# Moving three forms of the normed input and one set of weight sums to earlier heads

## What was changed

The three forms of the normed input, four operations of 128x1024 each, are made behind the heads 1, 2 and 3 instead of 5, 6 and 7 (counted from 0). The weight sums of the first pair's first projection are made behind head 6, ahead of that head's form in the old order, instead of behind the loop over the heads. No operation is added or left out, and no buffer changes.

```diff
-FORM_AT = {5: (0, (0, 0), (4, 1)), 6: (1, (0, 0), (0, 1)), 7: (2, (4, 0), (4, 1))}
+FORM_AT = {1: (0, (0, 0), (4, 1)), 2: (1, (0, 0), (0, 1)), 3: (2, (4, 0), (4, 1))}
...
                     E.tensor_tensor_scan(z, gbc[:, h:h + 1].broadcast_to((128, SUB)), z,
                                          sc[:, SUB - 1:SUB] if s else carry[:, h:h + 1],
                                          ALU.mult, ALU.add).then_inc(S["mscan"], 1)
+                if h == H1 - 2:
+                    att_sums(0)
                 if h in FORM_AT:
                     m, x, y = FORM_AT[h]
                     for p in range(4):
                         att_form(two(aforms[m][:, p * NTOK:(p + 1) * NTOK]), p, lnpair(x[0] + p, x[1]),
                                  lnpair(y[0] + p, y[1]), ALU.add)
-            att_sums(0)
             E.wait_ge(S["mq"], 2 * H1)
             E.wait_ge(S["cv"], 3 * NCH)
             E.wait_ge(S["at"], 12)
```

## What the kernel has to compute

```python
h = _layernorm(x)                                  # the normed input
xc = silu(causal_conv(h, conv_w, K=4) + conv_b)
q, k, v = h @ Wq.T, h @ Wk.T, h @ Wv.T             # 16 heads of 128
gate = sigmoid(xc @ gate_w.T + gate_b)
kv = l2norm(k) * v
S_t = gamma * S_{t-1} + kv_t                       # scan over the tokens
y = (gate * S * l2norm(q)) @ Wo.T
x = x + layernorm(y) * ln_w + ln_b
x = x + fwht(silu(layernorm(x) @ W1.T) * (layernorm(x) @ W3.T)) @ W2.T
```

## Baseline

| | |
|---|---|
| time, median of 3 runs | 2143.98 us (2143.45 to 2144.89) |
| the profiled execution, its own time | 2147.29 us |
| span of its slowest core (core 2) | 2145.7 us |
| TensorE (PE) busy | 2079.8 us, 97% of the span |
| VectorE (DVE) busy | 1448.3 us, 67% |
| ScalarE (ACT) busy | 696.7 us, 32% |
| mean granted TensorE clock, core 2 | 0.995 |

### Its profile

How to read it: one execution, slowest core, us unless ns; L and a number is a source line. 1 busy time by engine, 2 the same in 40 slices (tenths; PEclk the granted TensorE clock), 3 DMA queues, 4 the chain that set the end, 5 groups by cost and what they waited for, 6 DMA issues and landing times.

```text
span 2145.7 us, 29086 instructions; the slowest of 8 cores (2135.4 to 2145.7 us)
## 1 busy us (share of the span) xinstructions
PE 2079.8 (97%) x9422; PEld 939.9 (44%) x9614; DVE 1448.3 (67%) x2291; ACT 696.7 (32%) x1106; POOL 179.7 (8%) x344
## 2 busy tenths in 40 slices
PE   5999999989999999999999999999999999999999
PEld 2444444434444444444444444444444444444444
DVE  4768866786666127743888898888888885444442
ACT  3355346645555465421233332223333100000000
POOL 2000000000000100111000000000000000000000
PEclk9999999999999999999999999999999999999999
DMA  9844444434444974789854644444444756555552
GB/s 153 222 70 69 79 70 78 69 59 69 89 81 78 239 133 66 122 132 147 203 114 82 156 88 91 79 83 92 82 79 88 159 111 131 110 111 117 118 118 60
DMA packets 65731, 230.60 MB, mean 107 GB/s; under 512 B 6448, under 2 KB 6576, under 8 KB 64560
## 3 DMA queue, kind: packets, MB, share of 16 engines
q0 software_dynamic: 48960, 178.28, 48.6%
q1 hardware_dynamic: 16624, 50.44, 7.2%
HBM read 385.98 MB, written 20.97 MB: 190 GB/s over the span
## 4 chain that ended last, share of the span: by engine, by line
PE 81%; DVE 8%; issue 4%; DMA 3%; ACT 3%; DVEq 0%; POOL 0%; ACTq 0%; POOLq 0%
PE ps L774 29%; PE ps L379 26%; PE ps L787 18%; PE ps L560 5%; DMA xcv<-w 1%; PE ps L725 1%; DVE rc L866 1%; DMA wring<-w 1%; DMA att<-xdup 1%; DMA wring<-wv 1%; DVE att L893 0%; DVE att L869 0%; DVE rc L1254 0%; DVE xcv L869 0%; PE ps L421 0%
## 5 line engine op out<-in xcount | busy, mean ns | idle before, releaser
L379 PE MATMUL ps<-xcv,wring 128*128 128x512 bf16 x1127 | 252.5, 379 | 2.1 <-DVE xcv L869 0.7
L379 PE MATMUL ps<-att,wring 128*128 128x512 bf16 x1005 | 227.2, 379 | 1.1
L787 PE MATMUL ps<-x_sb,wring 128*128 128x512 bf16 x943 | 216.1, 379 | 0.9
L774 PE MATMUL ps<-xcv,wring 128*128 128x512 bf16 x848 | 203.3, 380 | 3.9 <-ACT sc L1693 3.0
L1736 POOL DMA_DIRECT2D wring<-w x208 | 109.7, 530 | 1144.8 <-PE ps L774 587.8
L774 PE MATMUL ps<-xcv,lnx 128*128 128x512 bf16 x846 | 203.4, 380 | 1.1 <-issue 0.2
L774 PE MATMUL ps<-lnx,wring 128*128 128x512 bf16 x847 | 202.6, 379 | 0.9
L379 PEld LDWEIGHTS ps<-xcv,wring 128*128 128x128 bf16 x1152 | 111.9, 98 | 136.4 <-issue 2.3
L379 PE MATMUL ps<-lnx,wring 128*128 128x512 bf16 x752 | 169.0, 379 | 0.5
L379 PEld LDWEIGHTS ps<-att,wring 128*128 128x128 bf16 x1024 | 100.1, 98 | 120.8
L1254 DVE TENSOR_TENSOR rc<-wring 128x512 bf16<-128x512 bf16 x60 | 25.5, 425 | 181.2 <-DMA wring<-w 180.1
(11 more groups left out here) (258 smaller groups left out, 2837.3 us busy)
## 6 DMA issues: line engine op xcount, KB each, us to landing
wring<-w POOLq DMA_DIRECT2D x208, 512.0 KB, 5.8
x_sb<-x SPq DMA_DIRECT2D x4, 4096.0 KB, 30.7
wring<-wk POOLq DMA_DIRECT2D x28, 512.0 KB, 5.9
wring<-wv POOLq DMA_DIRECT2D x28, 512.0 KB, 6.0
wring<-wq POOLq DMA_DIRECT2D x16, 512.0 KB, 5.8
wring<-wg POOLq DMA_DIRECT2D x16, 512.0 KB, 7.2
wring<-wo POOLq DMA_DIRECT2D x16, 512.0 KB, 11.8
res<-x_sb SPq DMA_DIRECT2D x8, 1024.0 KB, 30.0
```

Source lines behind the costliest of these rows:

```text
L379: mm = E.matmul(bank(bk), wv[:, c * 128:(c + 1) * 128], rhs(c), start=(c == 0), stop=(c == NCH - 1), skip_group_check=True)
L774: mm = E.matmul(bank(QB[v][out[m]]), lhs[m][:, c * 128:(c + 1) * 128], RHS[m][:, c * SUB:(c + 1) * SUB], start=(n < 4 and c == 0), stop=(c ...
L787: return E.matmul(bank(2 * (d % 2) + s), wbuf(L2[4 * d + u])[:, g * 512 + i * 128: g * 512 + (i + 1) * 128], half(hid_dn(c), s), start=fir ...
```

## Measured

Change in run time: -0.19%.

The changed kernel takes 2141.67 us (median of 17 runs) against 2144.89 us before (17 runs). Some runs on both sides fell into a slower state (2187 to 2561 us); without them the medians are 2140.5 us (12 runs) and 2144.3 us (14 runs), and the ratio is 0.9981 with a 95% interval of 0.9973 to 0.9989: about 4 us less.

The account below looks back on a forecast made before the run. TensorE was taken to bound the kernel (97% of the span), but to idle 8.49 us at the step to the paired heads. Winning some 6 us, or 3 if the clock falls, gave 2140.0 us between both cases, range 2137.6 to 2142.4.

Parts of the forecast that it names:

- The first product's wait goes, the third's comes: Step to the paired heads: first product starts at 448.8 instead of 457.31; TensorE waits about 4.7 us before the third.
- The forms cost nothing in the early heads: Early heads: the moved forms vanish, as VectorE waited 24.7 us on ScalarE's query norms against 7.4 us of forms moved.
- The clock decides between 3 and 6 us won: Wait ahead of the third product: clock kept wins some 6 us; clock fallen gives back about 3 us, leaving 3.
- the two cases: Clock kept in the wait: some 6 us won; clock fallen: third to sixth products at half speed, 3 us won.
- The other case: Clock stays up in the wait ahead of the third product: some 6 us won.
- The gain stays, since TensorE releases what follows: Behind the step to the paired heads: everything is released by TensorE, so the gain should stay.
- The way to a slower kernel: Early heads: three forms find no idle time, hold up TensorE's banks; about 2147.4 us; slower by over 0.2%: chance 0.04.

## Review

### Why the prediction was right

The main cause: the change takes VectorE work from between the last of the eight plainly computed heads and the differences of the normed input that the third product of the paired heads waits for. (TensorE takes the seven products in the order 1, 2, 3, 6, 4, 5, 7.) TensorE's wait at this step fell from 8.5 us ahead of product 1 to 4.6 us ahead of product 3, the stretch from the last plain product to product 5 from 20.5 us to 15.8 us (16.2 us in a second profile), and the kernel by about 4 us (ratio 0.9981). The two parts are unequal. With the three forms moved alone the stretch was 16.9 us; with the weight sums moved alone it was 20.8 us and the time that of before (ratio 0.9997), since the wait then only changed its place from the first product to the third. The sums pay once the forms are gone, and then about 1 us: product 3 starts 3.1 us earlier with them, but the low clock behind the wait then falls on products 3 and 6 and no longer on 1 and 2.

Step by step:

- *The first product's wait goes, the third's comes.* Right, and to size: a wait of about 4.7 us was forecast ahead of the third product, 4.58 us was measured; the product was to start 6.5 us earlier, and it starts 8.6 us behind the last plain product instead of 15.3 us, 6.7 us earlier. The last scan was to end 0.8 us later; it ends 6.1 us behind the last plain product instead of 5.3 us.
- *The forms cost nothing in the early heads.* Right: TensorE needed 172.85 us for the plain heads in both kernels. VectorE's waits for ScalarE's query norms fell only from 24.7 to 20.8 us, less than the 7.4 us moved, since head 5, which lost its form, waits more (7.6 us where it was 5.2 us). So head 5's form had cost nothing where it was; the forms of heads 6 and 7 were the ones in the way.
- *The clock decides between 3 and 6 us won.* The mechanism was right, the size off. The clock fell on all eight cores. What it was to give back, "about 3 us" from the third to the sixth product at half speed, is the mis-sized term. Products 3 and 6, which TensorE takes one after the other behind the wait, together took 4.75 to 6.23 us, core by core, instead of 3.46 us (two times 1.73 us at full speed), 1.3 to 2.8 us more; products 4 and 5 ran at full speed, 1.89 us each, on every core. And part of that time would have gone to a wait of product 4 for ScalarE's copy in any case. With 20 extra products in the wait, which kept the clock at 1.00 throughout, the stretch fell by 1.1 to 1.5 us and no more. So the won time is 4.3 to 4.7 us of the stretch and about 4 us of the kernel, between the two cases. The other case, some 6 us with the clock kept, is what the kernel with these extra products gave: 20.5 less 14.7 is 5.8 us.
- *The gain stays, since TensorE releases what follows.* The rows from product 5 on agree (1671.4 and 1670.3 us), though single cores differ by more than the gain.
- *The way to a slower kernel*, forms that hold up TensorE's banks in the early heads, did not come about, as the unchanged 172.85 us show.

The time forecast was 2140.0 us (2137.6 to 2142.4), against 2141.67 us in the median of all runs and 2140.5 us in that of the twelve fastest. That the figure came so close is in part luck: it was set between a case with the clock kept and one with the clock lost, the clock was lost on every core, and the price of that turned out at about half of the one forecast.

### What to carry to other kernels

A wait that the profile names first is not always the one to remove: look at what the engine will wait for next, and whether the same queue has to deliver that too. Here the weight sums moved alone were worth nothing, because the differences stood behind them in the same order of work, and because the low clock behind the wait moved with it, from products 1 and 2 to 3 and 6. What helps is to take work out of the crowded stretch into a place where that engine waits for others. And an engine that is relieved may only begin to wait for another: with the forms moved alone, of 2.4 us taken out ahead of the last scan 0.9 us came through.

### What the runs showed of the hardware

A wait of 4.6 us lowered TensorE's clock as surely as one of 8.5 us: in two profiles of the changed kernel all sixteen cores took 3.2 to 3.6 us for the eight matmuls behind it, where 1.89 us is their time at full speed. How long it stays low then differs by core. In the first profile four cores had the next eight matmuls back at 1.89 us and four at 2.7 to 3.0 us; on the four slower ones the time from the last plain product to product 5 was 16.2 to 16.6 us instead of 15.1 us. In the second profile one core had them back and seven had not. With 20 extra products in the wait the clock did not fall, and the eight cores agree to 0.02 us.

The eight matmuls at the low clock started 3.36 us ahead of what followed them in the kernel before (457.31 to 460.67 us), 420 ns each; at full clock the spacing is 1.72 us for eight, 215 ns each. The Trainium skill, "TensorE: Matmul & The Clock Gate", section "Wait — 56ns, not 53.3ns?", gives 426.7 and 215.7 ns for 512 columns at 1.2 and 2.4 GHz; the traces agree to within 2%.
